# Prefix stage over 86 tiles of 128 tokens in place of 96: the remainders of three images share a tile, the key that no longer fits goes into a spare row of the own tiles

## The chip, the cores and the metric

The program runs on the 8 cores of one Trainium2 chip. Each core computes 25 of the 196 tokens of all 64 images (the ranges of neighbouring cores overlap by a token or less). The metric is the device time in microseconds of the slowest core; lower is better. The core of the profile is core 0.

## The reference

Images of 3x224x224 pixels are cut into 196 patches of 768 values and embedded as tokens of 192 features. Two transformer blocks follow. What matters here is the attention of the first, which is linear and causal; cut to that:

```
h = patches @ W + b                                  # 64 images, 196 tokens, 192 features
latent = silu(rmsnorm(layernorm(h)) @ w_comp)        # 128
q, k, v = split(latent @ w_qkv);  q, k = rope(rmsnorm(q)), rope(rmsnorm(k))      # 12 heads of 16
k_f = elu(k) + 1;  gate = clip(1.2 * sigmoid(...) - 0.1, 0.05, 0.95)
kv_states = cumsum(k_f (x) v * gate * dt / (decay^t + 1e-8), over tokens) * decay^t
out = q_f . kv_states / clip(q_f . z_states, 1e-5)
```

So a token needs a sum over all tokens of its image that come before it, of keys times weighted values. After that come a gated feed-forward part, a feed-forward part with ternary weights (its threshold is a quantile of the weights' absolute values), softmax attention along another axis, and a quantised feed-forward part.

## The kernel before

**Stages.** `phase_p` (L382) is the prefix stage, `phase_a` (L1435) the attention of the own tokens and the gated part, `phase_b` the ternary part, `phase_c` the second block.

**The prefix stage.** A core embeds 171 tokens of each image (PREFIX, L50), projects them to keys, values and gates, and sums keys times weighted values into one state of 64 x 204 numbers an image (two images one above the other in 128 partitions). How many of the 171 come before the core's own tokens is told by data (`valid`), so all cores run the same work. An image has one full tile of 128 tokens and a remainder of 43 (SEG, L53). Two images are a step: tile 0 is the full tile of the even image, tile 1 holds both remainders, one from row 0 and one from row 64, tile 2 is the full tile of the odd image. So 32 steps of 3 tiles (PT, L52), 96 tiles.

**A step on TensorE** (L672 on; `steps`, L550, overlaps three steps: front of step n, middle of n-1, back of n-2): embed tile 1 of the step (L599, 12 instructions a tile), one product for a count of the search if one is due (L639), embed tile 2, project the latents of the step before (L608, 6 instructions), embed tile 0 of the next step, transpose the normed tile (L713, 6), sum the state of two steps before (`sum_state`, L611; L628, 24 instructions), the latent product (L728, 4). `embed` (L588) waits for the pixels and for a free one of two banks. `sum_state` waits for the features of the keys (VectorE, L1328), the weighted values (GpSimd, L1011, L1013), and until VectorE has kept the state before (L1408).

**The other engines in a step.** VectorE adds the bias to an embedded tile (L1142), makes the latent row (L1304), the rotation parts of the keys (L1335, L1338), a chain of small instructions for scales and gates (L1355 to L1401), and keeps the state (L1408). ScalarE takes squares (L765), norms (L852), copies the transposed tile (L873), squares and copies of the projection (L862 to L867), tanh and exp. GpSimd makes the scale of the norm (L1019, L1020), adds the rotation parts (L1025), scales the keys (L1002) and weights the values (L1005 to L1013).

**The quantile search** runs beside it: 31 bits, for each of which ScalarE counts two halves of the weights below a trial (L739), TensorE sums the counts (L639) and VectorE keeps the bit (`keep_bit`, L1144). `plan` (L534) spreads the bits over the steps: one at the end of a step, and one more within every third; it ends at step TALLY (27), and the results are taken in steps 27 to 30.

**Queues.** SP issues the pixels of a pair in one copy, two buffers deep, when the pair two before is embedded (L572 on); the tables of positions, rotations and validity are issued on ScalarE's queue at the start (`loads`), the search constants behind the second block on SP's. The pixels of the own tokens follow the last pair's. VectorE prepares the weights and the search in the first steps (`prepare`, L1056, `prepare_search`, L1097, `prepare_powers`, L1084, `prepare_a`, L1128).

**The own tokens.** Five images give 5 x 25 = 125 rows of a tile of 128 (PER_TILE, OWN_TILES = 13); 3 rows are spare and masked out of the scores (`mask`, one tile for all images). Seven couples of tiles go through `phase_a`; the first two are embedded at the end of the prefix stage (`embed_own`, L641). In body n of `phase_a` TensorE starts with the embedding of couple n (L1597), which waits for its pixels alone; GpSimd ends a body with the weighted values of the couple before (L2006 to L2015) and starts the next with L1925.

## Time and profile before

| | us |
|---|---|
| median of three runs | 945.3 (944.98 to 987.53) |
| the profiled execution | 944.5 |
| its span on core 0, the slowest of 8 (930.9 to 942.7) | 942.7 |
| prefix stage on core 0 | to about 461 |
| TensorE, VectorE, ScalarE, GpSimd busy | 828.9, 632.5, 500.6, 426.1 |
| a regular step of the prefix stage | 11.98 |

An engine's busy time is a share of the whole span; what sets the time of a stage is read from that stage: its timeline, and the waits before the instructions. The granted clock is that of TensorE, 1.00 for 2.4 GHz.

### The profile page before, as it was taken

How to read it: one execution, taken by the hardware profiler on the slowest of the kernel's cores; microseconds unless marked ns; L12 is line 12 of the kernel's file. 1: busy time of each engine (PE TensorE's matmuls, PEld its weight loads, DVE VectorE, ACT ScalarE, POOL GpSimd, SP SyncE). 2: the span in 40 equal slices, each digit the busy share in tenths (PEclk: the TensorE clock that was granted, in tenths of full speed). 3: DMA queues.
4: the chain of work that ended last, by engine and by line, in shares of the span. 5: the costliest groups of instructions: out<-in, count | busy, mean ns of one | idle time of the engine just before them, and what ended most of it. 6: DMA issues, size and time to landing. Idle time of an engine off the chain costs nothing. (4 is left out here: it accounts for less than half of the span.)

```text
span 942.7 us, 18908 instructions; the slowest of 8 cores (930.9 to 942.7 us)
## 1 busy us (share of the span) xinstructions
PE 828.9 (88%) x6443; PEld 686.3 (73%) x6443; DVE 632.5 (67%) x2239; ACT 500.6 (53%) x1212; POOL 426.1 (45%) x772
## 2 busy tenths in 40 slices
PE   4898999999999999895579998999978975999984
PEld 4776777778778787674456876877867975889863
DVE  3887787887777788777373575674543775576665
ACT  2677787677887875342333424433317731366662
POOL 2244444554444446356554544644354721124444
PEclk9999999999999999998688999999989987798985
DMA  7522222212222222310100000020006001101101
GB/s 219 163 90 102 101 102 102 100 53 101 102 102 102 102 102 101 118 35 1 34 34 34 2 18 1 3 63 2 1 1 142 26 25 26 29 22 26 33 14 30
DMA packets 28090, 57.94 MB, mean 61 GB/s; under 512 B 10145, under 2 KB 21498, under 8 KB 23930
## 3 DMA queue, kind: packets, MB, share of 16 engines
q1 hardware_dynamic: 26330, 56.38, 19.0%
q8 instruction: 51, 0.84, 0.4%
q10 hardware_dynamic: 1664, 0.36, 0.2%
q14 instruction: 45, 0.37, 0.1%
HBM read 54.20 MB, written 2.53 MB: 60 GB/s over the span
## 5 line engine op out<-in xcount | busy, mean ns | idle before, releaser
L599 PE MATMUL banks<-p_w_tok_centred,a_shared 128*128 128x192 f32 x1152 | 208.2, 334 | 13.5 <-DMA a_shared<-pre_pixels 13.5
L599 PEld LDWEIGHTS banks<-p_w_tok_centred,a_shared 128*128 128x128 f32 x1152 | 194.9, 194 | 32.1 <-DMA a_shared<-pre_pixels 13.8
L1002 POOL TENSOR_TENSOR p_k_rotated<-p_k_rotated,p_r_k 128x576 f32<-128x576 f32 x32 | 37.4, 1170 | 111.5 <-DVE p_r_k L1392 111.5
L608 PE MATMUL banks<-p_w_latent_outputs,p_lat 128*128 128x432 f32 x192 | 79.2, 550 | 9.4 <-DVE p_lat L1304 9.4
L1142 DVE TENSOR_TENSOR p_xc<-banks,p_b_tok_centred 128x192 f32<-128x192 f32 x96 | 33.4, 353 | 76.7 <-PE banks L599 75.5
L739 ACT ACTIVATE p_below<-a_shared,p_trial_key 128x1152 bf16<-128x1152 f32 x64 | 79.7, 1248 | 0.5 <-DVE p_trial_key L1150 0.4
L765 ACT ACTIVATE p_junk<-p_xc 128x192 f32<-128x192 f32 x96 | 34.5, 360 | 60.5 <-DVE p_xc L1142 59.4
L608 PEld LDWEIGHTS banks<-p_w_latent_outputs,p_lat 128*128 128x128 f32 x192 | 36.6, 197 | 35.4 <-issue 23.7
L1025 POOL TENSOR_TENSOR p_k_rotated<-p_k_cos_part,p_k_sin_part 128x576 f32<-128x576 f32 x32 | 45.0, 1407 | 28.7 <-DVE p_k_sin_part L1338 28.7
L628 PE MATMUL banks<-p_v_weighted,p_k_features 128*64 128x68 f32 (+1 forms) x768 | 54.5, 249 | 3.2 <-DVE p_k_features L1328 2.9
L628 PEld LDWEIGHTS banks<-p_v_weighted,p_k_features 128*64 128x64 f32 (+1 forms) x768 | 38.4, 135 | 21.2 <-issue 6.2
L852 ACT ACTIVATE p_xn<-p_xc,p_r_x 128x192 f32<-128x192 f32 x96 | 36.7, 444 | 31.6 <-POOL p_r_x L1020 31.4
L1585 PE MATMUL banks<-a_xf_t,f_w_gu 96*128 96x256 f32 (+1 forms) x224 | 50.7, 371 | 3.0 <-DVE a_gated L2111 2.4
L728 PE MATMUL banks<-p_xn_t,f_w_comp 96*128 96x384 f32 x128 | 49.8, 512 | 2.6 <-ACT p_xn_t L873 2.6
L1585 PEld LDWEIGHTS banks<-a_xf_t,f_w_gu 96*128 96x128 f32 x224 | 39.0, 193 | 8.6 <-DVE a_gated L2111 2.6
L2118 DVE TENSOR_TENSOR a_scores<-banks,f_mask 128x384 f32<-128x384 f32 x52 | 25.3, 549 | 21.3 <-PE banks L1613 21.3
L1338 DVE TENSOR_TENSOR p_k_sin_part<-banks,f_row 128x96 f32<-128x96 f32 x192 | 39.3, 245 | 0.0
L1011 POOL TENSOR_TENSOR p_v_weighted<-p_v_raw,p_gate 128x576 f32<-128x576 f32 x32 | 37.8, 1181 | 2.5
L1401 DVE SCALAR_TENSOR_TENSOR p_gate<-p_gate 128x36 f32<-128x36 f32 x32 | 33.1, 1034 | 3.3
L1019 POOL TENSOR_SCALAR p_r_x<-p_square_sums 128x3 f32<-128x3 f32 x32 | 6.3, 196 | 63.9 <-ACT p_junk L765 63.7
L1335 DVE TENSOR_TENSOR p_k_cos_part<-banks,f_row 128x192 f32<-128x192 f32 x96 | 33.6, 350 | 2.3 <-PE banks L608 2.0
L2421 PE MATMUL banks<-a_shared,b_gelu 128*128 128x193 f32 x156 | 29.7, 350 | 5.5 <-DVE b_h_new L2605 4.5
(528 smaller groups left out, 2108.5 us busy)
## 6 DMA issues: line engine op xcount, KB each, us to landing
a_shared<-pre_pixels SPq DMA_DIRECT2D x31, 1152.0 KB, 5.1
a_pixels<-pixels SPq DMA_DIRECT2D x6, 768.0 KB, 4.6
c_h_in<-h_after_b SPq DMA_DIRECT2D x26, 48.0 KB, 2.3
c_h_res<-h_after_b SPq DMA_DIRECT2D x26, 48.0 KB, 2.2
h_after_b<-b_h_new SPq DMA_DIRECT2D x13, 93.8 KB
a_shared<-pre_pixels SPq DMA_DIRECT2D x3, 384.0 KB, 10.0
a_shared<-q_w SPq DMA_DIRECT2D x2, 576.0 KB, 12.4
c_w<-l_w SPq DMA_DIRECT2D x2, 576.0 KB, 8.1
```

What stands on the lines that cost most here:

```text
L599: last = pe.matmul(h_p(n, c), pixels[:, p, k, c * 128:(c + 1) * 128], w_c[:, k, :], start=(k == 0), stop=(k == PIX_T - 1))
L608: pe.matmul(proj_p[:, c, :], lat[:, c * 128:(c + 1) * 128], w_k[:], start=True, stop=True)\
L628: last = pe.matmul(state_p[image, g * 4 * VE:(g + 1) * 4 * VE], k_f[tokens, p, c, 4 * g:4 * g + 4, :].rearrange("p a b -> p (a b)"), v_f[t ...
L728: last = pe.matmul(lat_p, F.w_comp[:, k, :], xn_t[:, k, :], start=(k == 0), stop=(k == KT - 1))
L739: return nc.scalar.activation(below[:, m, :], key[:, m, :], ACT.Sign, bias=trial[:, m:m + 1], scale=-1.0, accum_out=to)
L765: nc.scalar.activation(junk[:, c], xc[:, c, :], ACT.Square, accum_out=ss[:, p, c:c + 1]).then_inc(squared, 1)
L852: nc.scalar.activation(xn[:, c, :], xc[:, c, :], ACT.Copy, scale=r_x[:, p, c:c + 1]).then_inc(xn_ready, 1)
L1002: tt(heads(k_x), heads(k_x), r_k[:].unsqueeze(2).broadcast_to([128, C, DH]), ALU.mult).then_inc(scaled, 1)
L1011: tt(v_f[:, p, :, :, 0:DH].rearrange("p c h e -> p (c h) e"), heads(v_raw), G[4].unsqueeze(2).broadcast_to([128, C, DH]), ALU.mult)
L1025: tt(heads(k_x), heads(k_c), heads(k_s), ALU.add).then_inc(kx_ready, 1)
L1338: last = tt(k_s[:, c, :, a:a + 8], k_heads[:, c, :, b:b + 8], F.row[:, 1 + c, K_SIN + a:K_SIN + a + 8].unsqueeze(1).broadcast_to([128, H, ...
L1585: last = pe.matmul(gu_p[j % 2][:, part * N2:part * N2 + w], w_gu[:, k, part, j * 128:(j + 1) * 128], xf_t[:, k, 0:w], start=(k == 0), stop ...
```

## The change

The list of tiles is written out: 21 groups of three images and an odd image. A group has four tiles: the full tile of each image of a pair, the full tile of a single image, and one tile with the remainders of all three. The rows of the two 43-token remainders leave 21 rows free behind each; the single image's remainder goes there, 42 of its 43 rows. Its last key, and that of every image whose place in its own tile is 1, 2 or 3, is instead computed as one of the 3 spare rows of the own tiles, through the mask. 86 tiles go in 29 steps of three, so a step's tiles are no longer one pair.

- SP loads a pair's block for each group and, apart from it, the single image's 171 columns; it waits for the group two before. The tables (now 20 copies by ranges of rows) go from ScalarE's queue to SP's, behind the second block and ahead of the single image and the search constants. The pixels of the own tokens wait for the 83rd tile.
- GpSimd copies the single image's remainder into the block (`join_remainders`), a step before that tile is embedded, and sets last keys aside; `put_last_keys` copies them into the own pixels, couple by couple, and the embedding waits for that copy. The copies for couples 4 to 7 stand at the end of GpSimd's bodies of `phase_a`.
- The state sum runs in the 22 steps that hold a tile of remainders; three images there have two matmuls each per group of heads, over 408 columns of the bank. VectorE keeps it in one or two instructions. Features and values have three buffers in place of two.
- The search has its second bit in every second step, and ends at TALLY = 25 of 29.

```diff
-        F, N = front, PAIRS_OF_IMAGES
+        F, N = front, P_STEPS
...
+TILES = [tile for m, i in THREES[:-1] for tile in ((2 * m,), (2 * m + 1,), (i,), (2 * m, 2 * m + 1, i))] \
+    + [(ODD_ONE,), (None, ODD_ONE, None)]
+P_STEPS = -(-len(TILES) // PT)
...
+def put_last_keys(pool, own, n):
+    w, p = tiles_of(n), (n - 1) % 2
+    of = own.last_keys[:, :, 2 * N_LAST * (n - 1):2 * N_LAST * (n - 1) + N_LAST * w]
+    to = own.pixels[:, p, :, 0:w * FC].rearrange("p k (c n) -> p k c n", c=w)[:, :, :, FC - N_LAST:]
+    pool.wait_ge(own.pixels_in[p], landed(n, p))
+    pool.tensor_copy(to, of.rearrange("p k (c n) -> p k c n", c=w)).then_inc(own.last_keys_in, 1)
...
+        real, last = PER_TILE * OWN, SEG - 1
+        gap = 64 - SEG
+        self.table_loads = []
+        for to, of in ((self.rope_cs, t["rope"]), (self.position, t["position"])):
+            self.table_loads += [(to[0:real, 0:2], of[0:real, 0:2]), (to[real:FC, 1], of[real:FC, 1]),
+                                 (to[real:FC, 0:1], of[last, 2:3].partition_broadcast(N_LAST))]
+        for to, of in ((self.rope_cs[:, 2:3], t["rope"][:, 2:3]), (self.position[:, 2:3], t["position"][:, 2:3]),
+                       (self.valid[:, 1:2], t["valid"][:, 1:2])):
+            self.table_loads += [(to[0:SEG], of[0:SEG]), (to[SEG:64], of[0:gap]),
+                                 (to[64:64 + SEG], of[64:64 + SEG]), (to[64 + SEG:128], of[gap:2 * gap])]
+        self.table_loads += [(self.valid[:, 0:1], t["valid"][:, 0:1]),
+                             (self.last_there[real:FC], t["valid"][last, 1:2].partition_broadcast(N_LAST))]
...
-                if n % 3 == 0 and i != HIGH_BITS and i < SEARCHED:
+                if n % 2 and i != HIGH_BITS and i < SEARCHED:
...
+            load_single(0)
+            sp.dma_start(pixels[:, 0, :, 128:256], t["pre_pixels"][THREES[0][0]][:, :, 128:256])\
+                .then_inc(first_block_in[1], 16)
             load(sp, F.large_loads, constants)
-            for n in range(2, N + 1):
-                p = (n - 1) % 2
-                if n > 2:
-                    sp.wait_ge(tok_done, PT * (n - 2))
-                sp.dma_start(pixels[:, p], t["pre_pixels"][n - 1]).then_inc(pixels_in[p], 16)
-                if n == 2:
+            for k in range(1, GROUPS + 1):
+                if k > 1:
+                    sp.wait_ge(tok_done, 4 * (k - 1))
+                sp.dma_start(pixels[:, k % 2], t["pre_pixels"][THREES[k][0]]).then_inc(pixels_in[k % 2], 16)
+                if k == 1:
+                    sp.wait_ge(preset, 8)
+                    load(sp, F.table_loads, tables)
+                if k < GROUPS:
+                    load_single(k)
+                if k == 1:
                     load(sp, search_loads, search_constants)
...
+            sp.wait_ge(tok_done, 4 * GROUPS - 1)
...
             def sum_state(n):
-                p = (n - 1) % 2
+                if rest_slot(n) is None:
+                    return
...
-                    for tokens, c, image, first in of_images:
-                        last = pe.matmul(state_p[image, g * 4 * VE:(g + 1) * 4 * VE],
...
+                    for image, place, alone, of, slot in parts_of_state(n):
+                        half = slice(64 * (image % 2), 64 * (image % 2) + 64)
+                        to = state_p[half, alone * ST + g * 4 * VE:alone * ST + (g + 1) * 4 * VE]
+                        pe.matmul(to, k_f[:, (of - 1) % 3, slot, heads, :]..., v_f[:, (of - 1) % 3, slot, heads, :]..., start=True, stop=False)
+                        if place == 2:
+                            tokens, values = slice(0, 128), v_single[:, (sums_until(n) - 1) % 2, heads, :]
+                        else:
+                            tokens = slice(64 * place, 64 * place + SEG - last_key_is_own(image))
+                            values = v_f[tokens, b, c, heads, :]
+                        last = pe.matmul(to, k_f[tokens, b, c, heads, :]..., values..., start=False, stop=True)
...
+            def join_remainders(k):
+                def keep_last(image, of):
+                    tile, local = image // PER_TILE, image % PER_TILE
+                    if last_key_is_own(image):
+                        at = N_LAST * tile + local - WITH_LAST_KEY[0]
+                        nc.gpsimd.tensor_copy(own.last_keys[:, :, at:at + 1], of)
+                m, i = THREES[k]
+                pool.wait_ge(pixels_in[k % 2], 16 * (k // 2 + 1))
...
+                nc.gpsimd.tensor_copy(
+                    pixels[:, k % 2, :, 128:256].rearrange("p k (h n) -> p k h n", h=2)[:, :, :, SEG:],
+                    single_pixels[:, k % 2, :, at:at + SEG - 1].rearrange("p k (h n) -> p k h n", h=2)).then_inc(rest_ready, 1)
...
+                for k in range(GROUPS + 1):
+                    if n == max(1, step_of_embedding(4 * k + 3) - 1) or k == GROUPS and n == N - 1:
+                        join_remainders(k)
...
+                    if rest_slot(m) is not None:
+                        link(last)
+                        last = ts(v_single[:, (sums_until(m) - 1) % 2], v_f[:, b, rest_slot(m)],
+                                  F.of_single[:, 0:1], 0.0, ALU.mult, ALU.add)
...
# TensorE, embedding in phase_a
-                    pe.wait_ge(pixels_in[p], landed(n, p))
+                    pe.wait_ge(own.last_keys_in, n)
# GpSimd, end of a body of phase_a
+                if s0 and s0[0] < COUPLES:
+                    put_last_keys(pool, own, s0[0] + 1)
```

## Rows read from the trace of the kernel before

**Rows 1.** The page: busy time of each engine, and TensorE's 40 slices.
```profile
PE 828.9 (88%) x6443; PEld 686.3 (73%) x6443; DVE 632.5 (67%) x2239; ACT 500.6 (53%) x1212; POOL 426.1 (45%) x772
...
PE   4898999999999999895579998999978975999984
```
**Rows 2.** Busy time by window: stretch, its length, each engine's busy time, clock, DMA.
```profile
270.00:380.00 110.00, 108.40 (x694) 86.77 (x693) 88.00 (x396) 77.81 (x190) 55.23 (x81) 1.00 0.28 98
```
**Rows 3.** Timeline of TensorE: start us, duration us, line, operation, count [idle before].
```profile
50.76 0.86 PE L713 MATMUL banks<-a_ident,p_xn 128*96 128x128 f32 x6 [0.54 <-ACT p_xn L852]
...
252.31 0.82 PE L713 MATMUL banks<-a_ident,p_xn 128*96 128x128 f32 x6
253.06 1.67 PE L628 MATMUL banks<-p_v_weighted,p_k_features 128*64 128x68 f32 x24
254.67 1.56 PE L728 MATMUL banks<-p_xn_t,f_w_comp 96*128 96x384 f32 x4
256.06 2.12 PE L599 MATMUL banks<-p_w_tok_centred,a_shared 128*128 128x192 f32 x12
...
260.17 2.34 PE L608 MATMUL banks<-p_w_latent_outputs,p_lat 128*128 128x432 f32 x6
264.29 0.82 PE L713 MATMUL banks<-a_ident,p_xn 128*96 128x128 f32 x6
...
404.50 0.82 PE L713 MATMUL banks<-a_ident,p_xn 128*96 128x128 f32 x6
```
**Rows 4.** Timeline of TensorE at the end of the search.
```profile
382.41 0.27 PE L689 MATMUL banks<-a_ident,p_least_per_partition 128*2 128x128 f32 x1 [2.25 <-DVE p_least_per_partition L1261]
...
382.66 3.21 PE L599 MATMUL banks<-p_w_tok_centred,a_shared 128*128 128x192 f32 x12
385.66 3.06 PE L608 MATMUL banks<-p_w_latent_outputs,p_lat 128*128 128x432 f32 x6
...
400.27 2.44 PE L608 MATMUL banks<-p_w_latent_outputs,p_lat 128*128 128x432 f32 x6 [1.29 <-DVE p_lat L1304]
```
**Rows 5.** Groups by form, 45 to 410 us: the state sum's two forms; busy, mean.
```profile
L628 PE MATMUL banks<-p_v_weighted,p_k_features 128*64 128x68 f32 x348 | 29.5, 247 | 0.3 <-DVE p_least_everywhere L1278 0.3
L628 PE MATMUL banks<-p_v_weighted,p_k_features 64*64 64x68 f32 x348 | 29.2, 245 | 0.0
```
**Rows 6.** Timeline of TensorE: latent product of the first step.
```profile
27.73 1.53 PE L728 MATMUL banks<-p_xn_t,f_w_comp 96*128 96x384 f32 x4 [1.06 <-ACT p_xn_t L873]
```
**Rows 7.** Timelines of VectorE and GpSimd in the regular step.
```profile
268.49 1.09 DVE L1401 SCALAR_TENSOR_TENSOR p_gate<-p_gate 128x36 f32<-128x36 f32 x1
269.51 0.36 DVE L1408 TENSOR_TENSOR f_state<-banks,f_diag 128x204 f32<-128x204 f32 x1
269.79 0.54 DVE L1304 SCALAR_TENSOR_TENSOR p_lat<-p_lat_tanh,banks 128x384 f32<-128x384 f32 x1
...
268.37 1.17 POOL L1002 TENSOR_TENSOR p_k_rotated<-p_k_rotated,p_r_k 128x576 f32<-128x576 f32 x1 [3.65 <-DVE p_r_k L1392]
```
**Rows 8.** The start: timelines of SP's queue and VectorE, and one window.
```profile
3.85 4.87 SPq L561 DMA_DIRECT2D f_w_comp<-w_comp  x1
...
11.13 1.74 SPq L561 DMA_DIRECT2D a_shared<-q_w  x2
...
18.66 4.11 SPq L561 DMA_DIRECT2D f_diag<-diag  x8
...
26.33 0.14 DVE L1100 TENSOR_SCALAR p_rank<-p_rank 128x1 f32<-128x1 f32 x1
...
32.72 0.55 DVE L1304 SCALAR_TENSOR_TENSOR p_lat<-p_lat_tanh,banks 128x384 f32<-128x384 f32 x1
...
10.00:15.00 5.00, 5.00 (x18) 5.00 (x17) 1.40 (x6) 1.56 (x4) 0.00 (x0) 1.00 0.75 220
```
**Rows 9.** Timelines of TensorE and GpSimd, body 5 of the attention stage.
```profile
537.46 2.12 PE L1597 MATMUL banks<-f_w_tok,a_pixels 128*128 128x192 f32 x12
537.95 0.23 POOL L2015 COPY a_shared<-f_row 128x24 f32<-128x24 f32 x1
```

More of the change, by code:

```diff
@@ L68, with last_key_is_own, groups_of_three, rest_slot @@
 LOW_STEPS = 2
+WITH_LAST_KEY = (1, 2, 3)
+N_LAST = len(WITH_LAST_KEY)
+def last_key_is_own(image):
+    return image % PER_TILE in WITH_LAST_KEY
+def groups_of_three():
+    pairs = range(PAIRS_OF_IMAGES)
+    parted = [m for m in pairs if last_key_is_own(2 * m) and last_key_is_own(2 * m + 1)][:PAIRS_OF_IMAGES - GROUPS]
+    single = [i for m in parted for i in (2 * m, 2 * m + 1)]
+    return list(zip([m for m in pairs if m not in parted], single)) + [(single[-1] // 2, None)], single[-1]
+THREES, ODD_ONE = groups_of_three()
+TILES = [tile for m, i in THREES[:-1] for tile in ((2 * m,), (2 * m + 1,), (i,), (2 * m, 2 * m + 1, i))] \
+    + [(ODD_ONE,), (None, ODD_ONE, None)]
+P_STEPS = -(-len(TILES) // PT)
+def rest_slot(m):
+    return next((c for c, tile in enumerate(TILES[PT * (m - 1):PT * m]) if len(tile) == 3), None)
+def kind_of(m, c):
+    return 1 + (c == rest_slot(m))
+def sums_until(m):
+    return sum(rest_slot(i) is not None for i in range(1, m + 1))
+def parts_of_state(m):
+    tile = TILES[PT * (m - 1) + rest_slot(m)]
+    images = [i for i in tile if i is not None]
+    parts = []
+    for place, image in enumerate(tile):
+        if image is not None:
+            first = TILES.index((image,))
+            parts.append((image, place, len(images) > 1 and image ^ 1 not in images, first // PT + 1, first % PT))
+    return parts
+def step_of_embedding(at):
+    return max(1, at // PT + (at % PT > 0))
 def reuse(eng, done, n, bufs=2):
@@ L424, in phase_p @@
         k_e = sb("k_exp", [128, PT, H, DH])
[L425 removed]
+        k_f = front.own.h_all[:, 2:2 + 3 * PT, :].rearrange("p (b c) (h e) -> p b c h e", b=3, e=DH)
         reso = sb("reso", [128, PT, H, 4])
@@ L760, in square @@
             def square(n, c):
+                if not there(n, c):
+                    return
                 p = (n - 1) % 2
@@ L1139, in add_bias @@
             def add_bias(n, c):
+                if not there(n, c):
+                    return
                 dve.wait_ge(tok_done, PT * (n - 1) + c + 1)
```

189 lines of the change are left out of this document (130 added, 59 removed).

## Prediction

> **What bounds the kernel now.** I read the page first. TensorE is busy for 828.9 of 942.7 us, and of its 40 slices the 2nd to the 18th stand at 8 or 9 tenths [rows 1]. Those slices are the prefix stage, the one that the change shortens; it ends at about 461 us. In 110 us of that stage TensorE is busy for 108.4, VectorE for 88.0, ScalarE for 77.8 and GpSimd for 55.2, with the granted clock at 1.00 (2.4 GHz) [rows 2]. So a step costs what TensorE does in it. The timeline of TensorE gives one step: from one set of six transposes (L713) to the next are 11.98 us without a gap, of which the state sum (L628, 24 instructions) takes 1.61, from its own start to that of the latent product, and two embedded tiles with a count's product between them 4.11, so 2.05 a tile (L599) [rows 3]. From the transposes of step 3 (50.76 us) to those of step 31 (404.50) 353.7 us pass for 28 steps [rows 3]; 28 times 11.98 is 335.4, so 18 us are stalls. They sit in a few steps in which VectorE prepares weights or ends the quantile search, as the wait of 2.25 us for its least value at L689 [rows 4]. The profiled execution took 944.5 us, the median of the runs is 945.3; I make the sum against the first and add 0.8.
>
> **The steady steps.** The change turns 32 steps into 29. Counting the same way, from step 3 to step 28, there are 25 intervals in place of 28: -3 x 11.98 = -35.9 us. But the state sums are not fewer. There were 32 x 24 = 768 instructions; now 21 tiles hold the remainders of three images, with 2 matmuls for each image and group of heads, 36 instructions each, and one tile has 12: 768 again. They run in 22 steps. At 67 ns an instruction (1.61 / 24) the sum takes 2.41 us where there is one: 18 of the 25 intervals get +0.80, which is +14.4. The half-height form of this matmul has the same mean as the full one (245 and 247 ns), so fewer rows save nothing [rows 5]. The other 7 intervals lose the sum, -1.61, but not all of that is gained: the sum is what hides ScalarE's copy of the transposed tile. In the first step, which has no sum, TensorE stood for 1.06 us before the latent product [rows 6]. So each gains 0.6, together -4.3. Bounds for that wait are 0, if ScalarE gets to the copy earlier, and the 1.6 of the whole sum.
>
> The last step lacks one embedded tile, -2.05, and two later sums, those of steps 28 and 30, are longer by 0.80 each, +1.6; that of step 29 falls into TensorE's wait for the own tokens, before L655. Sum of all this: -35.9 + 14.4 - 4.3 - 2.05 + 1.6 = -26.2 us.
>
> **What is hidden.** VectorE gets a second copy of the state in the steps with a sum (0.36 us, the row of L1408). It lies between the gate chain and the latent row, and in the row's step that latent row ended at 270.3 while its reader, L608, could start only after two embedded tiles, near 272.2: 1.8 us of slack [rows 3, 7], 0.8 more where the sum is long. GpSimd gets copies that join the remainders (4 at most in each group of four tiles; the longest has 252 elements a partition, by L1002's 1.17 us for 576 some 0.5, the others 6 elements) ahead of L1002, before which it stands idle for 3.65 us, and one product more behind the values. At 0 for both; if the cover is gone, the first costs up to 0.4 us a step and the second up to 1 [rows 7].
>
> **A relief.** A step that VectorE sets does not become longer by the full 0.80, only by that 0.36. I count five such steps, some small stalls after the steps with two counts, and a wait of 1.29 for L1304 after the search [rows 4], which now falls behind the embedding of the own tokens (4 us of TensorE). I take -3.5, between 0 and -6.
>
> **The start.** SP now issues 20 small table copies after the second block of pixels and ahead of the search constants. Eight small copies took it 4.11 us, so 20 take 10.3. The pixels of the single image are 0.53 MB more in front of all that; the first copies keep SP for 4.87 us at L561, and 0.53 MB at the 220 GB/s of that stretch are 2.4 us more. The search constants, before issued by 12.9 us, are issued at about 9.7 + 2.4 + 0.7 + 10.3 + 3.6 = 27 us, and with the next single image in front there are 1.7 MB to move, 7.8 us at that rate, of which a little over 1 runs while SP still issues: 33.5. VectorE began with them at 26.33. It works them up in one piece until its latent row at 32.72, on which L608 waits. So TensorE gets its first latent later by 7.2 us, and begins again at half its clock: after an idle of 2.25 us an embedded tile took 3.21 us in place of 2.12 [rows 3, 4, 8]. I take +8.0. The low bound is 0 (the tables land beside other work), the high one +15 (each issue at 0.87 us, as the two of the search weights took 1.74) [rows 8].
>
> The Trainium skill, "DMA: Bandwidth & Descriptors", section "Why a DMA increments its semaphore by 16 and not by 1", says that a copy is shared out over as many engines as divide its outermost size. Tables of 43 rows would then go through one engine each, behind that engine's share of the big blocks, and the start would lie nearer its high bound; the rows show no copy of 43 rows, and my sum keeps the middle.
>
> **The attention stage.** The embedding there no longer waits for the pixels alone but for a GpSimd copy of the last keys, which is queued behind the weighted values of the body before. In body 5 TensorE started to embed at 537.46 us, and GpSimd ended the last copy of those values at 538.18. With a copy of 36 elements more (0.3 us, by 0.23 for 24) TensorE waits until 538.5, 1.1 us. Bodies 6 and 7 lie the same way; in body 4 GpSimd had just ended when TensorE came, so 0.3: +3.6 us. Bounds are 0 (a later wait makes it up) and +7 (each copy at 1.17 us, as L1002) [rows 7, 9]. The last such copy of the prefix stage stands at its end: +0.3.
>
> **The sum.** 944.5 - 26.2 - 3.5 + 8.0 + 3.6 + 0.3 = 926.7, with the 0.8 **927.5 us**, 1.9% less. That is just inside the 2% (18.9 us, to 926.4) which a measurement of this kernel can tell from no change.
>
> **Rivals.** (a) The start costs little. If the search constants land by the time VectorE asks for them, the 8.0 go and the sum is 919.5, faster by 2.7%. For it: they had some 13 us between issue and use before. Against: the issue alone now ends at about 27. With a start of +6.5 or less the result passes 2%. Together 0.42.
> (b) GpSimd or VectorE becomes the bound in the steps without a sum. They would last 11.98 as before and not 11.4, 4 us; and GpSimd's multiply L1002 was still running when L1401 ended with it, so its new copies could hold VectorE up by some 0.3 us in 21 steps, 6 more: 937.5. For it: VectorE is busy 9.6 us a step [rows 2]. Against: 1.8 us of slack [rows 7]. 0.12; it is within 2%.
> (c) The other side: the clock. The change puts a gap of 1.0 us into each of 7 steps and of 1.1 into 3 bodies, in a stretch that now has a granted clock of 1.00. If each gap throws TensorE to 1.2 GHz, each costs what the 2.25 us idle did, 1.09 on an embedded tile and 0.72 on the projection [rows 3, 4], 1.8 us; ten of them 18, and the start's restart and the idle of the tally's end some 5 more: 950.5, slower than before though within 2%. [...] To be slower by over 2% the lower clock would have to last over several steps. The Trainium skill, "TensorE: Matmul & The Clock Gate", section "HAM oscillation — how this bites in real kernels", has this as a loop that falls back at each wait; by that rule with every gap it would be these 950.5, and the rows after 1.06 and 1.29 us speak against it. 0.05 for slower than before, of it 0.04 past 2% together with a late start.
> (d) The change does not do what it says: the search needs 24 steps for its 31 bits and its tally ends in step 28, one before the last. If a count came late and held the steps, the three saved steps would be partly lost. ScalarE is busy for 8.5 us a step on average [rows 2] and has more than two to spare, so I fold this into (b).
>
> **How the numbers follow.** Forecast with its neighbourhood (926.4 to 935) 0.41, (a) 0.42, (b) 0.12, (c) 0.05. The range 917 to 940 takes in the bounds of the start and of the attention stage taken one at a time, and leaves out some of (a)'s far end and (c). Likeliest case alone: 926 to 932. Faster by over 2%: 0.42; within 2%: 0.54; slower: 0.04.
>
> **What would show it.** In the profile after: 86 x 12 instructions at L599's place and 768 of the state sum; intervals of transposes near 12.8 us in three of four steps and 11.4 in the fourth, with about 1 us idle before the latent product released by the copy of the transposed tile; the first latent product's reader at about 40 us in place of 33.3; SP busy issuing until about 27 us; an idle of 1 us before the embedding of bodies 5 to 7, released by GpSimd. I am wrong if the intervals with a sum stay at 12.0 (the matmuls overlap), if those without stay at 12 (another engine), or if the granted clock of the prefix stage falls under 0.95.

## The result, and the profile after

The changed kernel takes 972.9 to 979.0 us in its four undisturbed executions (median 975.5), where the kernel before takes 945.0 and 945.3: a ratio of 1.032 with a 95% interval of 1.026 to 1.039, slower by 3.2%, against a forecast of 927.5. (In some executions the cores of one die, or of both, are granted a lower clock and end later; a time given below is of an execution without that, unless the text names such cores.) The profiled execution took 972.9 us, with a span of 971.1 on its slowest core, core 1.

TensorE's share of the span is nearly as high as in [rows 1], 87% against 88%, and its clock row has eights and a seven in the prefix stage (the 3rd to the 18th digit) where the row of the kernel before, put first here, has nines.

```profile
PEclk9999999999999999998688999999989987798985
...
PE 846.4 (87%) x6275; PEld 698.5 (72%) x6275; DVE 618.8 (64%) x2135; ACT 484.5 (50%) x1158; POOL 427.9 (44%) x835
...
PEclk9799989979999899888687999999997997799985
```

The cores differ by more than 10 us in both kernels, so a stage is better compared by the median of its eight cores. The table is worked out from the timeline of TensorE on each core: the start of the transposes of step 3 and of the last step, of the first and fifth body's embedding in the attention stage, and the end.

```
median of 8 cores, us      to step 3   3 to last   last to att.   att. 1 to 5   rest    span
before                       52.1       367.4         45.4          142.0      331.5   939.9
after                        62.5       369.9         50.4          146.4      335.2   967.9
```

Three steps fewer, and the steps from the third to the last still take 2.5 us more. The start costs 10, what follows the search 5, the attention stage 4 and the rest 4. The timeline of TensorE on core 1 shows why (start, duration, line, operation, records, idle before):

```profile
30.26 2.90 PE L861 MATMUL banks<-p_xn_t,f_w_comp 96*128 96x384 f32 x4 [7.14 <-ACT p_xn_t L1009]
...
42.10 3.40 PE L733 MATMUL banks<-p_w_latent_outputs,p_lat 128*128 128x432 f32 x6 [3.28 <-DVE p_lat L1493]
...
136.09 2.93 PE L861 MATMUL banks<-p_xn_t,f_w_comp 96*128 96x384 f32 x4
138.82 3.90 PE L724 MATMUL banks<-p_w_tok_centred,a_shared 128*128 128x192 f32 x12
...
223.87 0.82 PE L846 MATMUL banks<-a_ident,p_xn 128*96 128x128 f32 x6
224.62 0.33 PE L756 MATMUL banks<-p_v_weighted,a_h_all 128*64 128x68 f32 x2
224.88 0.33 PE L763 MATMUL banks<-p_v_weighted,a_h_all 42*64 42x68 f32 x2
225.14 0.33 PE L756 MATMUL banks<-p_v_weighted,a_h_all 128*64 128x68 f32 x2
225.41 0.33 PE L763 MATMUL banks<-p_v_weighted,a_h_all 43*64 43x68 f32 x2
225.67 0.33 PE L756 MATMUL banks<-p_v_weighted,a_h_all 128*64 128x68 f32 x2
225.84 0.28 PE L763 MATMUL banks<-weighted_of_single_image,a_h_all 128*64 128x68 f32 x2
...
228.61 1.56 PE L861 MATMUL banks<-p_xn_t,f_w_comp 96*128 96x384 f32 x4
...
561.68 2.22 PE L1792 MATMUL banks<-f_w_tok,a_pixels 128*128 128x192 f32 x12 [0.74 <-POOL a_pixels L322]
```

The state sum that begins at 224.62 ends where the latent product begins, at 228.61: 3.99 us for 36 records, 111 ns each, where the sum before took 67 ns each [rows 3]. (Each f32 matmul of the sum leaves two records, so a sum has 18 matmuls, before 12.) From a full-height matmul to a short one and back, starts are 0.26 us apart; from full to full, at 225.67, only 0.17.

Behind some sums the next instructions run at half speed: at 136.09 the latent product took 2.93 us in place of 1.56, the embedding 3.90 in place of 2.12. The windows of core 1 (stretch, length, busy times, then the granted clock and the DMA engines' share) say the same:

```profile
60.00:390.00 330.00, 319.24 (x1839) 256.83 (x1838) 239.77 (x1038) 222.44 (x520) 153.84 (x274) 0.95 0.27 91
...
120.00:136.00 16.00, 14.66 (x92) 11.47 (x90) 13.47 (x71) 12.18 (x29) 7.83 (x14) 0.99 0.32 111
136.00:142.00 6.00, 6.00 (x16) 4.70 (x15) 2.72 (x5) 1.92 (x5) 2.60 (x6) 0.50 0.01 4
```

0.50 is 1.2 GHz, 0.99 nearly 2.4. On core 1 six steps last 17.2 to 17.6 us where their like last 13.9 to 14.5; core 7 has none that long and ends 14 us earlier. The start, on the timelines of SP's queue, VectorE and GpSimd of core 1:

```profile
13.49 1.44 SPq L663 DMA_DIRECT2D f_rope_cs<-rope  x3
...
16.17 4.89 SPq L663 DMA_DIRECT2D f_rope_cs<-rope  x4
...
26.59 0.90 SPq L663 DMA_DIRECT2D a_shared<-q_w  x2
...
26.39 0.20 DVE L1251 TENSOR_REDUCE f_rest_of_single_image<-a_ident 128x2 f32<-128x42 f32 x1 [3.00 <-DMA f_last_key_there<-valid]
35.10 0.15 DVE L1286 TENSOR_SCALAR p_rank<-p_rank 128x1 f32<-128x1 f32 x1 [6.16 <-DMA a_shared<-q_w]
...
561.41 0.21 POOL L322 COPY a_pixels<-a_h_all 128x36 f32<-128x36 f32 x1
```

The table copies occupy SP from 13.5 us until it can issue the search weights at 26.6; VectorE, which had them at 26.33 [rows 8], begins with them at 35.10.

### The profile page after: what moved, and what is told of

It is laid out like the page before. It is cut to its first block and busy times, and to the rows that moved or that the text cites. A ratio compares the mean times of both kernels' runs of the same rounds, so it can differ in the third digit from the quotient of the medians.

```text
span 971.1 us, 18453 instructions; the slowest of 8 cores (957.1 to 971.1 us)
## 1 busy us (share of the span) xinstructions
PE 846.4 (87%) x6275; PEld 698.5 (72%) x6275; DVE 618.8 (64%) x2135; ACT 484.5 (50%) x1158; POOL 427.9 (44%) x835
## 5 line engine op out<-in xcount | busy, mean ns | idle before, releaser
L724 PEld LDWEIGHTS banks<-p_w_tok_centred,a_shared 128*128 128x128 f32 x780 | 143.2, 208 | 24.2 <-issue 10.9
L724 PE MATMUL banks<-p_w_tok_centred,a_shared 128*128 128x192 f32 x780 | 151.5, 351 | 9.3 <-DMA a_shared<-pre_pixels 9.2
L901 ACT ACTIVATE p_junk<-p_xc 128x192 bf16<-128x192 f32 x86 | 31.3, 364 | 75.0 <-DVE p_xc L1331 74.3
L756 PE MATMUL banks<-p_v_weighted,a_h_all 128*64 128x68 f32 x384 | 56.2, 248 | 4.0 <-DVE a_h_all L1518 3.6
L724 PEld LDWEIGHTS banks<-p_w_tok_centred,a_pixels 128*128 128x128 f32 x252 | 43.2, 196 | 6.6 <-issue 3.5
L724 PE MATMUL banks<-p_w_tok_centred,a_pixels 128*128 128x192 f32 x252 | 46.2, 334 | 1.2 <-DMA a_pixels<-pre_pixels 1.2
L756 PEld LDWEIGHTS banks<-p_v_weighted,a_h_all 128*64 128x64 f32 x384 | 33.8, 137 | 17.7 <-issue 4.3
L861 PEld LDWEIGHTS banks<-p_xn_t,f_w_comp 96*128 96x128 f32 x116 | 23.4, 224 | 29.4 <-issue 12.2
L763 PE MATMUL banks<-p_v_weighted,a_h_all 43*64 43x68 f32 (+1 forms) x258 | 43.0, 247 | 0.0
L959 ACT ACTIVATE p_lat_tanh<-banks 128x384 f32<-128x384 f32 x29 | 14.1, 487 | 57.8 <-PE banks L861 57.8
```

What stands on the lines that cost most here:

```text
L724: last = pe.matmul(h_p(n, c), of[:, k, :], w_c[:, k, :], start=(k == 0), stop=(k == PIX_T - 1))
L756: pe.matmul(to, k_f[:, (of - 1) % 3, slot, heads, :].rearrange("p a b -> p (a b)"), v_f[:, (of - 1) % 3, slot, heads, :].rearrange("p a b ...
L763: last = pe.matmul(to, k_f[tokens, b, c, heads, :].rearrange("p a b -> p (a b)"), values.rearrange("p a b -> p (a b)"), start=False, stop= ...
L861: last = pe.matmul(lat_p, F.w_comp[:, k, :], xn_t[:, k, :], start=(k == 0), stop=(k == KT - 1))
L901: nc.scalar.activation(junk[:, c], xc[:, c, :], ACT.Square, accum_out=ss[:, p, c:c + 1]).then_inc(squared, 1)
```

## The experiments

Two possible causes had to be parted first: the order of the matmuls in a sum (image by image, so that heights alternate), or what the sum is made of (short matmuls, three images). The comparisons use the same table of medians.

**1. The kernel before, with only the order changed.**

```diff
-                of_images = ((slice(0, 128), 0, lower, True), (slice(0, 128), 2, upper, True),
-                             (lower, 1, lower, False), (upper, 1, upper, False))
+                of_images = ((slice(0, 128), 0, lower, True), (lower, 1, lower, False),
+                             (slice(0, 128), 2, upper, True), (upper, 1, upper, False))
```

> The kernel before with one edit: the 24 matmuls of a step's state sum are issued image by image (full-height, 64-row remainder, full-height, 64-row remainder in each group of four heads) in place of full, full, rest, rest. Nothing else of the change is in it. Theory A (the order is what costs: two full-height matmuls that write different halves of the rows ran side by side, and each change of the matmul's height is paid in the open): 12 pairs of a sum at the 0.26 us from start to start that the kernel after shows, 3.1 us for a sum against 1.61, so +1.5 us in each of 32 steps, some +48 us, near 993 us, and more if the granted clock falls as well. Rival B (the 42- and 43-row remainders, or the third image of a sum, or something else in the kernel after is what costs): the time stays at 945.

Measured: 986.9 us, a median span of 982.0, 42 more than before, where 48 were expected. On core 2's timeline the sum takes 3.13 us (81.77 to 84.90) for the same 24 records:

```profile
81.02 0.82 PE L713 MATMUL banks<-a_ident,p_xn 128*96 128x128 f32 x6
81.77 3.20 PE L628 MATMUL banks<-p_v_weighted,p_k_features 128*64 128x68 f32 x24
84.90 1.56 PE L728 MATMUL banks<-p_xn_t,f_w_comp 96*128 96x384 f32 x4
```

So the order alone makes the kernel before slower than the change is. The steps grew by 1.25 us each (403.5 us against 367.4 for 29 of them), where the sum grew by 1.52: the other 0.27 had been stalls. The two heights' records still have a mean duration of 252 and 249 ns, while the distance of their starts doubled: the duration of a record is not its price.

**2. to 4. The change, with the sum in other orders.** All keep its 18 matmuls. The second issues the full-height ones first, each group of heads beginning with one for either half of the result's rows (they cannot alternate throughout: with the third image, three of four write the same half), then the short ones, lower beside upper. The third does the same half by half (`full` and `rest` issue the two matmuls of one image and one group of heads; `single_` holds the image with a full tile of its own, `pairs_` the other two). Both also set the start flag of an accumulation only on the first matmul of each half; the first and the fourth experiment leave the flags as they were.

```diff
-                for g in range(HG):
...
-                    for image, place, alone, of, slot in parts_of_state(n):
...
+                for part in sorted(pairs_ + single_, key=lambda p: p[0] % 2):
+                    for g in range(HG):
+                        full(g, part)
+                for part in single_:
+                    for g in range(HG):
+                        rest(g, part)
+                for part in sorted(pairs_):
+                    for g in range(HG):
+                        last = rest(g, part)
```

The fourth keeps the change's order and makes every matmul full height. It leaves out the choice of an image's own rows in the shared tile:

```diff
-                            tokens = slice(64 * place, 64 * place + SEG - last_key_is_own(image))
+                            tokens = slice(0, 128)
```

> The kernel after with the same 36 matmuls of a state sum in another order: all full-height ones first, alternating between the lower and the upper half, then the 42- and 43-row ones, lower beside upper. Theory A (order): 18 full-height and 18 short ones with one change of height, pairs that run side by side at the 67 ns an instruction of the kernel before or a little more: 1.7 to 2.4 us for a sum in place of 3.95, so about -2 us in each of 21 steps, -35 to -47 us, and the falls of the clock that stood right behind the sums (0 to -16 us) with them: 912 to 940 us against 973. Rival B (a 42- or 43-row matmul is itself dear, 0.2 us and more wherever it stands): a sum stays over 3.5 us and the time within 10 us of 973.

> As the run before it, one change of height a sum, but the full-height matmuls go half by half (all of the lower, then all of the upper), so that neighbours write the same half and none runs beside the next. It parts the two halves of theory A. If only the changes of height cost: the sum is as short as in the alternating order and the time the same. If running side by side saves as well: full to full in the same half stood 0.11 to 0.17 us apart in the kernel after, so 18 of them take 2 us or more where the alternating order needs 1.2, a sum of some 2.6 us, and the time is 10 to 20 us above the alternating order.

> The kernel after in its own order, image by image, with the remainders' matmuls at the full 128 rows in place of 42 or 43, so that no change of height is left. It leaves out of the computation the selection of an image's rows within the shared tile: each of these matmuls sums over all rows of it. If the change of height is what costs: 36 matmuls at 60 to 110 ns, 2.2 to 3.3 us a sum in place of 3.95, and the time falls by 10 to 35 us. If the cost is the row count or the operands of the shared tile: a sum stays near 3.95 us and the time at 973.

```
median of 8 cores, us      to step 3   3 to last   last to att.   att. 1 to 5   rest    span    sum, first to last start
after                        62.5       369.9         50.4          146.4      335.2   967.9    3.6 to 3.8
2, halves alternate          62.9       342.6         46.8          146.6      334.3   938.3    1.57
3, half by half              61.5       336.6         46.9          146.6      333.8   926.9    1.73 to 1.91
4, all full height           62.2       337.4         46.9          146.4      334.3   926.3    1.41
```

The third took 933.7 us in its profiled run and the fourth 934.0, some 40 less than the change. The second was at 944.1 at best; in its profile four cores had a granted clock of 0.89 to 0.90 over the span, and the other four took 337 to 342 us from step 3 to the last, as the third's (335 to 341) did. The timeline of the third on core 0:

```profile
249.96 0.82 PE L872 MATMUL banks<-a_ident,p_xn 128*96 128x128 f32 x6
250.71 1.10 PE L765 MATMUL banks<-p_v_weighted,a_h_all 128*64 128x68 f32 x18
251.64 0.52 PE L779 MATMUL banks<-weighted_of_single_image,a_h_all 128*64 128x68 f32 x6
252.09 0.74 PE L779 MATMUL banks<-p_v_weighted,a_h_all 42*64 42x68 f32 x12
252.76 1.56 PE L887 MATMUL banks<-p_xn_t,f_w_comp 96*128 96x384 f32 x4
...
262.40 0.84 PE L872 MATMUL banks<-a_ident,p_xn 128*96 128x128 f32 x6
264.36 1.56 PE L887 MATMUL banks<-p_xn_t,f_w_comp 96*128 96x384 f32 x4 [1.12 <-ACT p_xn_t L1035]
...
274.28 0.86 PE L872 MATMUL banks<-a_ident,p_xn 128*96 128x128 f32 x6 [0.22 <-ACT p_xn L1014]
```

The same 36 records now take 2.05 us here and 1.88 in every other sum, 52 to 57 ns each; a step with a sum is 12.3 to 12.8 us, one without (262.40 to 274.28) 11.88. The fourth, image by image as in the change but without short matmuls, is as fast (core 2):

```profile
281.77 0.35 PE L756 MATMUL banks<-p_v_weighted,a_h_all 128*64 128x68 f32 x4
281.94 0.30 PE L763 MATMUL banks<-p_v_weighted,a_h_all 128*64 128x68 f32 x4
...
283.34 1.56 PE L861 MATMUL banks<-p_xn_t,f_w_comp 96*128 96x384 f32 x4
```

So neither the third image nor the place of the operands costs anything, nor adding at once to what the matmul before has just written, which the fourth still does; and the 42- and 43-row matmuls are cheap next to each other. It is the change of height between neighbours. The starts of single records, in us, show its form (core 2):

```
before                              experiment 1
270.209  128 rows, lower            81.771  128 rows
270.216  128 rows, upper            81.882  128 rows (second record of the same matmul)
270.319, 270.326  their second      82.035   64 rows
270.478   64 rows, lower            82.145   64 rows (second)
270.485   64 rows, upper            82.294  128 rows
270.588, 270.595  their second      82.404  128 rows (second)
270.744  128 rows of the next       82.556   64 rows
```

A stretch of one height costs 0.26 us for its first matmul. A matmul of the other half of the rows starts 7 ns beside it and comes free; one of the same half behind it adds 0.12. Counted from the first start to that of the latent product, the kernel before pays 6 stretches of 0.26 (1.6 us), experiment 1 pays 12 (3.1), and the change 13 with five more full-height matmuls at 0.12 (4.0, measured 3.99). Experiments 2 and 4 come out as well: two stretches with ten more matmuls of the same half, 1.7 (measured 1.72), and one with eleven more, 1.6 (1.53 to 1.58). My expectation of 10 to 20 us between the second and the third order was wrong: their sums differ by 0.2 us and (10, below) their steps by nothing.

The Trainium skill, "TensorEngine Tiling (Array Packing)", section "Key Properties", says that a change of the tiling mode, not just of the tile, drains TensorE. By that rule each of the change's 128-row and 42-row neighbours pays a drain, and 42 to 43 rows pays none; the starts agree, with 0.26 us against 0.12 for the first, and 6 ns from a 42-row matmul to a 43-row one for the other half in experiment 3.

**5. to 7. The other two costs, on top of the third order.** The fifth has the tables of kinds laid out by the host; the sixth moves the copy of the spare rows ahead of GpSimd's other work of a body; the seventh has both.

```diff
-        self.table_loads = []
-        for to, of in ((self.rope_cs, t["rope"]), (self.position, t["position"])):
-            self.table_loads += [...]
...
+        self.table_loads = [(self.position[:], t["position"]), (self.valid[:], t["valid"]),
+                            (self.rope_cs[:], t["rope"]), (self.last_there[:], t["last_there"])]
...
-                if k == 1:
-                    sp.wait_ge(preset, 8)
-                    load(sp, F.table_loads, tables)
...
+            load(act, F.table_loads, tables)
```

```diff
+                if s0 and s0[0] < COUPLES:
+                    put_last_keys(nc.gpsimd, own, s0[0] + 1)
                 if s0:
                     scales_x(*s0)
...
-                if s0 and s0[0] < COUPLES:
-                    put_last_keys(nc.gpsimd, own, s0[0] + 1)
```

> The kernel after with the state sums grouped by height, half by half (the third experiment's order), and the tables of kinds (rope, position, validity, mask) laid out by the host, so that they come in the four whole copies of ScalarE's queue that the kernel before had, in place of 16 pieces that SP issues behind the first pixels. Theory (the late start is the pieces on SP's queue, 13.5 to 25.3 us, and what is queued behind them): the second tile step's transposes begin near 39 us in place of 49 (medians over the cores), as before, and the end is 8 to 10 us earlier than the grouped order alone, 918 to 922 us. Rival (the late start is something else: the first pixels of three images, the preset of six more small tiles on GpSimd): it stays at 46 us or later and the end moves by less than 4 us.

> The kernel after with the grouped state sums, and GpSimd's copy of the two spare pixel rows (put_last_keys) ahead of its other work of a body in place of behind it. Theory (in the attention stage TensorE's embedding waits 0.7 us a body for this copy, and the pitch of a body is 36.7 us on most cores against 35.7 to 35.9): the first to the fifth body's embedding takes 143 us in place of 146.6, the end 3 to 4 us earlier than the grouped order alone. Rival (the pitch is set by another wait or by the longer tile, and the copy was only the last to end): 146 us and no gain.

> The kernel after with all three edits: state sums grouped by height, tables laid out by the host, the copy of the spare rows ahead in the attention stage. If the three costs are separate they add: 928 us for the grouped order alone on a median core, minus 8 to 10, minus 3 to 4: 914 to 918 us against 945 for the kernel before, a ratio of 0.97. If the start or the attention stage only hides another wait: 922 us or more.

```
median of 8 cores, us      to step 3   3 to last   last to att.   att. 1 to 5   rest    span
3, half by half              61.5       336.6         46.9          146.6      333.8   926.9
5, and tables by the host    55.6       339.4         47.0          146.7      334.3   923.8
6, and the early copy        61.7       337.9         46.7          142.6      332.0   919.6
7, both                      55.1       337.5         46.7          142.8      331.7   915.5
```

The fifth gives back 6 of the 10 us of the start. (It took 938.5 us, not the expected 918 to 922: in its profile cores 2 and 3 had a granted clock of 0.90 and ended last, at 937, while its median span is 3 us under the third's.) Its own rows, core 6:

```profile
15.51 2.82 SPq L652 DMA_DIRECT2D a_shared<-q_w  x2
...
28.80 0.15 DVE L1298 TENSOR_SCALAR p_rank<-p_rank 128x1 f32<-128x1 f32 x1 [3.44 <-DMA a_shared<-q_w]
```

VectorE has the search weights at 28.80, where it had them at 35.10 on core 1 of the change. (The pieces on SP's queue were 20; my expectation miscounted.) 3.5 us stay (55.6 against 52.1 before the change); the pixels of the single image are still in front (2.4 in my working), so the expected 8 to 10 was too much. The sixth took 926.2 us in its profiled run and gives back 4 us between the first and the fifth body and 1.8 behind them; its embedding no longer waits, and GpSimd's copy (for the body after) has long been made when its reader comes (core 0, TensorE and GpSimd):

```profile
513.59 2.12 PE L1818 MATMUL banks<-f_w_tok,a_pixels 128*128 128x192 f32 x12
...
516.35 0.21 POOL L322 COPY a_pixels<-a_h_all 128x36 f32<-128x36 f32 x1
```

The seventh adds up. With what the fifth gave back at the start and the sixth in the attention stage and behind it, 926.9 - 5.9 - 4.0 - 1.8 = 915.2, measured 915.5. Timed, it takes 918.7 to 923.9 us, 0.976 of the kernel before with an interval of 0.973 to 0.979: clear of the noise, it is faster than both kernels. Its slowest core lies 5 us above the median one, which my 914 to 918 had not allowed for.

**8. The gap in a step without a sum.** On top of the seventh, the next step's second tile is embedded ahead of the latents.

```diff
-                if front_:
+                if front_ and n not in ahead:
                     embed(n, 1)
...
+                if front_ and back and rest_slot(n - 2) is None and n + 1 < N:
+                    embed(n + 1, 1)
+                    ahead.add(n + 1)
```

> As the run with all three edits, and in a step without a state sum TensorE embeds the next step's second tile before the latents, where it now waits 1.1 us for ScalarE's copy of the transposes. Theory (that wait is TensorE's alone and can be filled): each of some 7 steps without a sum is up to 1.0 us shorter, 11.9 to about 11.0, the end 4 to 8 us earlier. Rival (a step without a sum is set by the chain through VectorE and ScalarE, whose latents then come 0.9 us later, and TensorE waits as long elsewhere): a step stays at 11.9 us or longer and the end within 2 us.

Measured: 0.976 (0.975 to 0.978), as without it, and a median span of 916.0. The rival is right. Core 1:

```profile
260.23 0.84 PE L859 MATMUL banks<-a_ident,p_xn 128*96 128x128 f32 x6
260.90 2.12 PE L710 MATMUL banks<-p_w_tok_centred,a_pixels 128*128 128x192 f32 x12
262.86 1.46 PE L877 MATMUL banks<-p_xn_t,f_w_comp 96*128 96x384 f32 x4
264.68 0.27 PE L784 MATMUL banks<-p_counts,p_ones_rounded 128*128 128x2 f32 x1 [0.36 <-ACT p_below L889]
...
272.14 0.86 PE L859 MATMUL banks<-a_ident,p_xn 128*96 128x128 f32 x6 [1.01 <-ACT p_xn L1005]
```

The gap is filled and comes back before the transposes, which wait for the normalized tile: 11.91 us from 260.23 to 272.14. Such a step is set by the chain that leads through the other engines to that tile, not by TensorE; which of them holds the chain up was not tested.

**9. and 10. The price list, tested.** Both have the tables and the copy of the seventh. The ninth takes the order of the kernel before within each group of heads, the tenth the alternating order.

> The kernel after with the tables by the host and the early copy, and the order that the kernel before had within each group of four heads: its full-height matmuls, then its short ones (three groups, so six stretches of one height a sum where the change has fourteen and the grouped order two). It tests a price read from the runs so far: each change of height costs 0.26 us from start to start in place of the 0.12 us (or less, where the halves alternate) that a matmul takes behind one of its own height. Theory: a group is 0.26 for the change, three or four more full-height matmuls at up to 0.12, 0.26 for the two short ones, some 0.75 us, a sum from first to last start 2.0 to 2.2 us against 1.8 for the grouped order and 3.7 for the change, and the time 3 to 8 us above the grouped order's 922. Rival (only matmuls of the same half in a row are slow, height plays no part): as the change's own sum, over 3 us, and 945 or more.

> As the run with all three edits, with the full-height matmuls in the order that alternates between the halves (the second experiment's). Its sum was 1.57 us from first to last start against 1.79. Theory: 21 sums at 0.2 us less, the time 2 to 5 us below the 922 of the run with all three edits. Rival: the 0.2 us is lost in the steps, which then wait for the normalized tile from ScalarE instead: the same time within 2 us.

(The change has thirteen stretches, not the fourteen written there.) The ninth's sum takes 2.12 to 2.17 us from first to last start, inside the 2.0 to 2.2 worked out from 0.26 and 0.12. Its groups of heads on core 3, 0.77 apart:

```profile
276.77 0.45 PE L751 MATMUL banks<-p_v_weighted,a_h_all 128*64 128x68 f32 x6
277.06 0.28 PE L765 MATMUL banks<-weighted_of_single_image,a_h_all 128*64 128x68 f32 x2
277.27 0.34 PE L765 MATMUL banks<-p_v_weighted,a_h_all 43*64 43x68 f32 x4
277.54 0.45 PE L751 MATMUL banks<-p_v_weighted,a_h_all 128*64 128x68 f32 x6
```

Its best times are 924.8 to 928.9 and its median span 917.5, 2 us over the seventh's. The tenth has sums of 1.57 us from first to last start and the seventh 1.73 or 1.91, yet away from the start and the end of the search the steps are the same in both, 12.3 to 12.8 with a sum and 11.8 to 12.1 without: its rival holds, what a sum saves is waited for elsewhere in the step. The median spans are 914.6 and 915.5. Best times 920.1 and 923.0. Taken alone against the kernel before, neither is clear of the noise of its own runs (0.972, 0.954 to 0.990, and 0.966, 0.948 to 0.984); what they test is read from the traces.

**11. The clock.** The third order, with each matmul of a sum followed by a second one of its height: the same again, except that the single image's second matmul is joined by a repeat of its first. Most products are so added to the state twice, and the result is not that of the reference.

```diff
                     for g in range(HG):
                         full(g, part)
+                        full(g, part)
...
                     for g in range(HG):
+                        full(g, part)
                         rest(g, part)
...
                     for g in range(HG):
+                        rest(g, part)
                         last = rest(g, part)
```

> The kernel after with the state sums grouped by height, half by half, and each matmul of a sum issued twice in a row (72 instruction records in place of 36, with two changes of height as before). It leaves the computation wrong in one part: most products are added to the state twice. It asks why the granted clock of the change's prefix stage fell to half behind some sums (0.95 to 0.97 over 60 to 390 us on most cores) and did not in the grouped order (0.98 to 1.00). Theory 1 (the open changes of height leave TensorE idle inside the sum, and the clock answers to that): a sum of 3.3 to 3.7 us, as long as the change's, but dense; the clock stays at 0.98 to 1.00 and the time is about 928 + 21 x 1.6, near 962 us. Theory 2 (a sum of that length of small matmuls is enough, dense or not): the clock falls as in the change, 0.95 to 0.97, and the time is 970 us or more.

The sum is 3.97 us long (252.97 to 256.94 on core 4), as in the change, and its steps with one last 14.2 to 14.5. But the granted clock of 60 to 390 us is 1.00 on all eight cores:

```profile
252.97 2.08 PE L765 MATMUL banks<-p_v_weighted,a_h_all 128*64 128x68 f32 x37
...
255.56 1.45 PE L779 MATMUL banks<-p_v_weighted,a_h_all 43*64 43x68 f32 x24
256.94 0.59 PE L890 MATMUL banks<-p_xn_t,f_w_comp 96*128 96x384 f32 x1
```

```profile
60.00:390.00 330.00, 320.59 (x2562) 273.81 (x2563) 250.07 (x1077) 224.89 (x529) 162.45 (x282) 1.00 0.28 95
```

Theory 1 holds: a sum as long as the change's, but dense, leaves the clock alone. What is left as the cause in the change are the changes of height, 12 in each sum, in each of which TensorE starts nothing for some 0.15 us. That is by exclusion, and their number is not all of it: experiment 1 has 11 in a sum of 3.1 us, in every step, and its clock fell less. In the change the clock over this stretch was 0.95 to 0.99, in experiment 1 0.97 to 0.99, and in the third order 0.98 to 1.00. From the third to the last step this run takes 363.3 us and the change 369.9 (up to 380.1): the longer sums cost 27 us over the third order, the clock 7 on a median core and 17 on the slowest one. The time of its profiled run was 971.5, set by two cores that lost clock behind the search; its median span is 955.3.

The Trainium skill, "TensorE: Matmul & The Clock Gate", section "A second HAM failure mode: psum-queue depth-cycling", describes micro-idles between groups of matmuls, there from cycling through PSUM banks, that make the clock go up and down. By that rule the change's clock would fall and a dense sum's would not, and the two traces (0.95 to 0.99, and 1.00) agree.

## Why the prediction was wrong

**The step that failed is the price of the state sum.** I took "67 ns an instruction" from a sum of one order and put it on a sum of another. The term was +14.4 us, 18 times 0.80; measured, a sum takes 3.99 us and not 2.41, 2.4 more than before and three times the increase that I had. The diff shows the order changed, from full, full, rest, rest to image by image, and that alone should have raised the question. I dismissed it by the equal means of the two forms [rows 5]: "fewer rows save nothing" is true of those records and says nothing of what lies between two of them. A price per record could be carried over only with its neighbours.

**The clock.** Rival (c) had the clock fall, but from a wrong cause. The gaps of 0.9 to 1.1 us before latent products and embeddings, from which it worked out its price, stand in the grouped versions too, at a clock of 0.98 to 1.00. The Trainium skill, "TensorE: Matmul & The Clock Gate", section "HAM oscillation — how this bites in real kernels", which I had named for this rival, tells of waits for a DMA that are longer than these gaps. Even the idle of 2.25 us that gave me the price was followed by a slow tile (3.21 and 2.98 us) on two cores of the kernel before only; on the six others the same tile took 2.20 us (core 3):

```profile
381.85 0.27 PE L689 MATMUL banks<-a_ident,p_least_per_partition 128*2 128x128 f32 x1 [2.25 <-DVE p_least_per_partition L1261]
...
382.10 2.20 PE L599 MATMUL banks<-p_w_tok_centred,a_shared 128*128 128x192 f32 x12
```

It was the sums that brought the clock down, 7 to 17 us, and this comes from the same step as above.

**With that step mended** (the third order) the kernel took 933.7 us, 6 over the forecast, and even this is partly chance, since two other terms cancel. The grouped sum takes 1.88 or 2.05 us and not 2.41, which gives some 0.4 back in 18 steps; but a step without a sum takes 11.9 us and not 11.4, as a chain through the other engines sets it (near to my rival (b), experiment 8), and a step with one went below 12.3 in no order, with sums of 1.6 to 1.7 us as little as with 1.9 (experiments 4 and 10). My term of -4.3 was in truth near zero.

**The start** went as written. I expected the projection at about 40 us and SP busy until 27; they were 42.1 and 27.5 on core 1. The term was +8.0, measured +10.4 on the median core, inside its bounds. That 6 of it are the 20 table copies is shown by experiment 5; the 3.5 left fit the pixels in front, which no run took away. TensorE began again at half clock, as assumed: 2.90 us at 30.26 for a product of 1.56. I had cited the Trainium skill, "DMA: Bandwidth & Descriptors", for a start nearer the high bound; it came out between my middle and that bound, and no run here isolates that rule.

**The attention stage** too: an idle of 0.74 us before the embedding, released by GpSimd's copy, where I had 1.1; 4.4 us from the first to the fifth body and, behind them, 2 more that I did not have, against a term of +3.6. Experiment 6 takes both away.

**What follows the search** is 5.0 us longer. The third order leaves 1.5 of it, so 3.5 are again the long sums.

**The counts** were right: 768 records of the state sum, 86 tiles. "Wrong if the granted clock of the prefix stage falls under 0.95" was not quite reached (0.95 on two cores, 60 to 390 us), and I had tied that sign to the gaps alone. The chance of a slower kernel, 0.04, was too small since each way to it that I priced was a wait; that a group of instructions might itself become dearer was priced at one number with no upper bound. Everything else that I could not see in the trace had two bounds, and this one, the largest term after the steps themselves, had none.

## What to carry to other kernels

When an edit reorders small matmuls, count the stretches of equal height, not the matmuls: here a stretch costs 0.26 us, a further matmul of its height 0.12, and one that writes the other half of the result's rows beside it nothing. Take the price of an instruction from the distance of starts in the order in which it will stand, and give it an upper bound where its neighbours change. And when an idle that is filled leaves the step as long as it was, look for it in front of the next wait.

## What the runs showed that I had not expected

- Across a change between 128 and 64, 43 or 42 rows two matmuls start 0.26 us apart, in place of 0.12; between 43 and 42 rows nothing is added.
- Matmuls of the two halves of the result's rows start 7 ns apart and share their time, in the kernel before as well; the profile's grouped line, with its mean of 247 ns, hides it.
- Behind part of the sums with twelve such changes the granted clock was 0.50 for some 6 us, where it had been 0.99; behind sums as long, of 36 dense matmuls, it stayed at 1.00 on every core.
